# Attention on one Trainium2 core: ScalarE's store of a group's front rows moves to the next group, its two halves apart

## The chip, the cores and the metric

The kernel runs on 1 core of a Trainium2 chip. The metric is the device time of one execution in microseconds (us). The engines are named as in the profile: PE is TensorE, DVE is VectorE, ACT is ScalarE, POOL is GpSimd, SP is SyncE. PEld is PE's weight load.

## The reference

Three sublayers on x of 8 x 256 tokens with 256 numbers each: half a mixture of experts, an attention, and half a mixture of experts again, with the same expert weights.

```
x = x + 0.5 * ffn(layernorm(x), router, experts)
x = x + attention(layernorm(x), W_in, b_in, W_out, b_out, gamma, beta)
x = x + 0.5 * ffn(layernorm(x), router, experts)

attention(X):
    Xn = layernorm(X, gamma, beta)
    Q, K, V = split(Xn @ W_in + b_in)
    K, V = rotary(K), rotary(V)               # half of the columns
    A = sum over the 256 tokens of (K / |K|) * (V / |V|)
    A = 0.5 * A + 0.5
    return (A[:, None, :] * Q) @ W_out + b_out + X
```

The ffn takes the 4 best of 16 experts for each token. A has one value per batch and column, so the kernel scales the rows of W_out by it: one pair of scaled weights for each batch.

## The kernel before

The 2048 tokens lie in 16 tiles of 128 rows; four tiles are a group (NG = 4, GT = 4), so a group holds two batches. Every engine has its own program, and they meet only at semaphores. Each program is written out in order, and each engine runs its own in that order.

The attention stage (in this trace about 350 to 475 us) is one loop on each engine, with g as the group. It does three things at once: it ends the first ffn (DVE's `combine`, L1187, adds four weighted expert outputs to a tile of X), it does the attention, and it does the front of the second ffn for the group before: normalise the attention's result, turn it, take the router's logits, and store the normalised rows as two float16 halves for the later gather. What each engine issues for group g, for the steps that matter here:

- **PE** (L840 to L866): it turns the normalised rows of group g (L634), makes keys and values (L825), turns the front's rows of group g-1 (L634), makes the queries (L836), then `mix` (L794, the sum A into bank 4; it waits for DVE's `rkv`), then the front's router (L643; it waits for DVE's `amix`), then `project` (L809, L811; it waits for the scaled weights `aw`).
- **DVE** (L1275 to L1301): four times `rotate` (L1213 to L1222) with combines between, `norms_of` (L1229, L1231, which gives `rkv`), six combines of the next group's third and fourth tile (`combine_two` at L1287), `mixed` (L1238, which copies A out of bank 4 and gives `amix`), two more combines, the normalisation of the next group (`twice_normalised`, L1245 to L1259), `residual` (L1270, L1273; it waits for the projection), and the front's `normalise` (L913). In the last group (g = 3) there is no next group, and the combines are left out.
- **ACT** (L581 to L616): the two square roots for the next rows (`twice_normal_std`, L568, L569), copies of the turned rows (L589), the front's square root (L443), the copies of keys and values (L546, L552), the sums (L578), the front's turned rows (L470), the queries' copies (L611, two instructions into `qT`), `mix_weights` (L562, four instructions, the scaled weights `aw`; it waits for `amix`), `split_hi` (L450, the high half of a group's front rows, `xs` from `xn`), and `store_xn` (L454, the DMA of both halves to `xn_dram`; it waits for the low half).
- **POOL** (L401 to L418): four times the rotary's second product (L411) and one product of the other columns (L415), then `split_lo` (L346, the low half: `xn` minus `xs`, one instruction over 128 x 1024). It waits for `split_hi`.

The loop runs five times: the front of group g-1 is done in turn g, and turn 4 holds only the front of group 3. Nothing reads `xn_dram` before the gathers, which start at about 510 us.

Of the kernel before, what the change touches and what calls it, by code (L numbers as in the profile page):

```python
# [33 lines left out]
NG = NT // GT  # L34
# [52 lines left out]
def macaron_kernel(nc, x, consts, consts16, rbias, pweights, w_in, w_out, w_exp, bias, out):  # L87
# [11 lines left out]
    with ExitStack() as ctx:  # L99
# [148 lines left out]
        def front_slot(g):  # L248

            return 2 * (g % 2)  # L250
# [5 lines left out]
        def pwt(name):  # L256
            at, w = PW[name]
            return pw[:, at:at + w]
# [178 lines left out]
        def _(act):  # L437
            act.wait_ge(ones_set, 3)

            def std_of(s, count, b):  # L440

                act.wait_ge(s["var"], count)
                nc.scalar.activation(rstd[:, b, :], mv[:, b, :, 1], ACT.Sqrt, bias=epsc[:, 0:1]).then_inc(s["std"], 1)  # L443

            def split_hi(s, g, xb):

                act.wait_ge(s["xn"], g + 1)
                if g >= 2:
                    act.wait_ge(s["xn_stored"][g % 2], 16 * (g // 2))
                nc.scalar.activation(xs[:, g % 2, :, 0:D], xn[:, xb], ACT.Copy).then_inc(s["xhi"], 1)  # L450

            def store_xn(s, g):
                act.wait_ge(s["xlo"], g + 1)
                nc.scalar.dma_start(xn_v[:, g * GT:(g + 1) * GT, :], xs[:, g % 2]).then_inc(s["xn_stored"][g % 2], 16)  # L454
# [11 lines left out]
            def take_xnT(s, g, b, tb):  # L466

                for c in range(C):
                    act.wait_ge(s["xn_ps"], C * g + c + 1)
                    nc.scalar.activation(xnT[:, tb, c, :], bank[b + c][:, :], ACT.Copy).then_inc(s["xnT"], 1)  # L470
# [68 lines left out]
            def take_kv(s, g, t):  # L539

                n = g * GT + t
                act.wait_ge(s["kv_ps"], n + 1)
                if g >= 1:
                    act.wait_ge(s["kvprod"], GT * g)
                    act.wait_ge(s["kvpass"], GT * g)
                nc.scalar.activation(kv[:, t, :], bank[2 + n % 2][:, :], ACT.Copy).then_inc(s["kv"], 1)  # L546
                if t == 0 and g >= 1:
                    act.wait_ge(s["norm"], g)
                for m in range(2):
                    if n or m:  # L550
                        act.wait_ge(s["ssq"], 2 * n + m)
                    nc.scalar.activation(junk, bank[2 + n % 2][:, m * D:(m + 1) * D], ACT.Square,  # L552
                                         accum_out=ssq[:, t, m:m + 1]).then_inc(s["ssq"], 1)

            def mix_weights(s, g):

                act.wait_ge(s["amix"], g + 1)
                if g >= 1:
                    act.wait_ge(s["o_ps"], GT * g)
                for b in range(2):  # L560
                    for c in range(C):
                        m = nc.scalar.activation(aw[:, b, c, :], wout[:, c, :], ACT.Copy, scale=amix[:, b, c:c + 1])  # L562
                    m.then_inc(s["aw"], 1)

            def twice_normal_std(s, g):

                act.wait_ge(s["var"], g + 1)
                nc.scalar.activation(rstd[:, 0, :], mv[:, 0, :, 1], ACT.Sqrt, bias=epsc[:, 0:1]).then_inc(s["std"], 1)  # L568
                nc.scalar.activation(rstd[:, 1, :], mv[:, 0, :, 1], ACT.Sqrt, bias=epsc[:, 1:2],  # L569
                                     scale=1.0 + EPS).then_inc(s["std"], 1)  # L570

            def add_normalised(s, g):

                act.wait_ge(s["xn"], g + 1)
                act.wait_ge(s["shift"], g + 1)
                for t in range(GT):
                    n = g * GT + t
                    nc.scalar.activation(X[:, n, :], X[:, n, :], ACT.Identity, bias=shift[:, g % 2, 1, t:t + 1],  # L578
                                         scale=shift[:, g % 2, 0, t:t + 1]).then_inc(s["xsum"], 1)

            def attention(s, front):  # L581
                for g in range(NG + 1):
                    if g < NG:
                        twice_normal_std(s, g)
                        if g >= 1:
                            act.wait_ge(s["q_ps"], C * g)
                        for c in range(C):
                            act.wait_ge(s["xn_ps"], C * g + c + 1)
                            nc.scalar.activation(xnT[:, 0, c, :], bank[c][:, :], ACT.Identity,  # L589
                                                 bias=pwt("beta")[:, c:c + 1],  # L590
                                                 scale=pwt("gamma")[:, c:c + 1]).then_inc(s["xnT"], 1)
                    if g >= 1:
                        std_of(front, g, 2)
                    if g < NG:
                        for t in range(GT):
                            take_kv(s, g, t)
                        act.wait_ge(s["ssq"], 2 * GT * (g + 1))
                        if g >= 1:
                            act.wait_ge(s["rkv"], g)
                        nc.scalar.activation(nrm[:, :, :], ssq[:, :, :], ACT.Sqrt).then_inc(s["norm"], 1)  # L600
                        add_normalised(s, g)
                    if g >= 1:
                        if g >= 2:
                            act.wait_ge(front["logit_ps"], g - 1)
                        take_xnT(front, g - 1, 0, 1)
                    if g < NG:
                        for c in range(C):
                            act.wait_ge(s["q_ps"], C * g + c + 1)
                            if g >= 1:
                                act.wait_ge(s["o_ps"], GT * g)  # L610
                            nc.scalar.activation(qT[:, c, :], bank[5 + c][:, :], ACT.Identity,  # L611
                                                 bias=pwt("bq")[:, c:c + 1]).then_inc(s["qT"], 1)
                        mix_weights(s, g)
                    if g >= 1:
                        split_hi(front, g - 1, front_slot(g - 1))
                        store_xn(front, g - 1)  # L616

            act.wait_ge(pw_in, 48)
            ffn_front(ffn[0])
            tile_loop(ffn[0])  # L620
            attention(att, ffn[1])
            weights_exp(ffn[1])
            tile_loop(ffn[1])
# [762 lines left out]
```

## Time and profile before

| | us |
|---|---|
| median of 3 runs | 767.74 |
| lowest and highest | 767.16, 768.23 |
| profiled execution | 765.71 |
| its span, first to last instruction | 763.8 |
| mean granted clock of PE, share of full | 0.857 |

Busy over the span: PE 569.6 us, DVE 544.3 us, POOL 368.5 us, ACT 326.9 us. Most of that is the two expert loops. Of the stage that the change touches, the timeline is what tells most: one line for each instruction, or for a run of instructions of one source line, with start and duration, and in brackets how long the engine was idle before it and what let it go. Several instructions in one line are marked xN, and the duration is then that of them all. A start can be a little ahead of the end of the instruction in front.

### The profile page before, as it was taken

What the parts mean: (1) busy time and instruction counts of PE and PEld (TensorE: products, weight loads), DVE (VectorE), ACT (ScalarE), POOL (GpSimd) and SP (SyncE); (2) the same over time, 40 slices, a digit from 0 to 9 for tenths busy, and PEclk for the clock granted to TensorE, in tenths of its full rate; (3) what the DMA queues carried; (4) which work ended last, traced back from release to release, by engine and by line L of the source; (5) the groups of instructions that cost most, each with busy time, mean ns of one, the idle gap of its engine ahead of it and who ended that gap; (6) DMA issues with size and microseconds to landing.
All of it is one profiled execution on the core that took longest, in us unless ns stands there. A gap on an engine that the chain in (4) does not pass through costs nothing.

```text
span 763.8 us, 13176 instructions
## 1 busy us (share of the span) xinstructions
PE 569.6 (75%) x3302; PEld 358.7 (47%) x3346; DVE 544.3 (71%) x1506; ACT 326.9 (43%) x828; POOL 368.5 (48%) x390
## 2 busy tenths in 40 slices
PE   0872333999999999944789895439999999999800
PEld 0871211566656565622446654114566656665500
DVE  3789994777776777735887764975777777777567
ACT  0433441555555555531564572004555555555400
POOL 0410003577777777730222222355777777777500
PEclk9986555999999999985898896558999999999955
DMA  9690004576667676735311001016667666768378
GB/s 324 223 377 2 0 1 125 138 151 158 151 153 159 148 161 149 152 120 184 111 55 56 28 0 56 1 26 133 153 149 161 148 159 150 154 160 143 102 260 297
DMA packets 117876, 102.67 MB, mean 134 GB/s; under 512 B 92790, under 2 KB 101127, under 8 KB 117808
## 3 DMA queue, kind: packets, MB, share of 16 engines
q1 hardware_dynamic: 98288, 56.04, 27.1%
q0 software_dynamic: 15296, 41.60, 21.7%
q10 hardware_dynamic: 4224, 4.19, 1.7%
q8 instruction: 34, 0.56, 0.3%
q14 instruction: 34, 0.28, 0.1%
HBM read 54.00 MB, written 27.08 MB: 106 GB/s over the span
## 4 chain that ended last, share of the span: by engine, by line
PE 43%; DVE 23%; POOL 11%; issue 10%; DMA 10%; ACT 2%; SPq 1%; DVEq 0%; POOLq 0%; ACTq 0%
PE bank L745 18%; PE bank L766 9%; POOL y_dram L371 6%; POOL work L364 5%; PE bank L733 4%; DVE X L1187 4%; DVE wexp L989 4%; DVE work L1105 3%; PE bank L754 3%; DVE work L1108 3%; DMA work<-y_dram 3%; PE bank L643 3%; DMA work<-xn_dram,gidx 3%; DMA work<-work 3%; PE bank L634 2%
## 5 line engine op out<-in xcount | busy, mean ns | idle before, releaser
L745 PE MATMUL bank<-wexp,work 128*128 x948 | 235.0, 385 | 23.5 <-DMA work<-work 20.5
L364 POOL DMA_INDIRECT work<-xn_dram,gidx x158 | 154.7, 979 | 140.7 <-DVE gidx L1135 86.9
L371 POOL DMA_INDIRECT y_dram<-work,sidx x158 | 157.8, 999 | 63.9 <-issue 41.2
L1156 DVE TENSOR_SCALAR work<-bank,cols 128x256 f32<-128x256 f32 x158 | 85.9, 544 | 116.0 <-ACT work L497 110.6
L497 ACT ACTIVATE work<-bank,cols 128x256 f32<-128x256 f32 x158 | 75.0, 475 | 159.5 <-ACT cols L504 88.2
L745 PEld LDWEIGHTS bank<-wexp,work 128*128 128x128 f16 x948 | 93.1, 98 | 103.9 <-issue 21.3
L766 PE MATMUL bank<-wexp,work 128*128 x948 | 131.4, 274 | 5.2 <-DVE work L1169 5.1
L766 PEld LDWEIGHTS bank<-wexp,work 128*128 128x128 f16 x948 | 81.8, 97 | 30.4 <-issue 8.3
L733 PE MATMUL bank<-biases,pick 128*128 128x256 bf16 (+1 forms) x276 | 88.9, 322 | 0.0
L520 ACT ACTIVATE work<-bank,cols 128x256 f32<-128x256 f32 x158 | 74.9, 474 | 23.8 <-PE bank L766 8.8
L1158 DVE SCALAR_TENSOR_TENSOR work<-bank,cols,work 128x256 f32<-128x256 f32 x158 | 76.5, 484 | 5.6
L1169 DVE SCALAR_TENSOR_TENSOR work<-bank,cols,work 128x256 f16<-128x256 f32 x158 | 75.4, 478 | 3.0 <-ACT work L513 3.0
L513 ACT ACTIVATE work<-bank,cols 128x256 f16<-128x256 f32 x158 | 73.8, 467 | 0.0
L1163 DVE SCALAR_TENSOR_TENSOR work<-work 128x256 f32<-128x256 f32 x158 | 67.3, 426 | 5.5
L754 PE MATMUL bank<-cst,work 128*128 128x128 f32 x316 | 60.3, 273 | 0.0
L754 PEld LDWEIGHTS bank<-cst,work 128*128 128x128 f32 x316 | 44.3, 141 | 29.8
L720 PE MATMUL bank<-work 128*128 128x80 f16 x128 | 29.2, 250 | 37.1 <-DVE work L1108 30.6
L504 ACT ACTIVATE cols<-table 128x6 f32 x158 | 31.4, 199 | 49.3 <-DVE sidx L1146 48.9
L634 PE MATMUL bank<-cst,xn 128*128 128x128 f32 x96 | 16.9, 335 | 42.4 <-DVE xn L913 24.3
L1187 DVE SCALAR_TENSOR_TENSOR X<-work,wk,X 128x256 f32<-128x256 f32 x88 | 39.9, 511 | 11.7 <-DMA work<-y_dram 11.5
L346 POOL TENSOR_TENSOR xs<-xn,xs 128x1024 f16<-128x1024 f32 x8 | 17.0, 2128 | 60.6 <-ACT xs L450 60.6
L411 POOL TENSOR_TENSOR work<-work,cst 128x256 f32<-128x256 f32 x16 | 12.6, 787 | 69.2 <-ACT work L546 67.6
(157 smaller groups left out, 671.5 us busy)
## 6 DMA issues: line engine op xcount, KB each, us to landing
work<-y_dram SPq DMA_DIRECT2D x22, 512.0 KB, 4.1
wexp<-in_w_exp SPq DMA_DIRECT2D x14, 768.0 KB, 8.1
yc<-y_dram SPq DMA_DIRECT2D x10, 512.0 KB, 4.3
xn_dram<-xs ACTq DMA_DIRECT2D x8, 512.0 KB, 3.2
work<-xn_dram,gidx POOLq DMA_INDIRECT x158
work<-work SPq DMA_TRANSPOSE x158
y_dram<-work,sidx POOLq DMA_INDIRECT x158
X<-in_x SPq DMA_DIRECT2D x4, 512.0 KB, 6.9
```

Source lines behind the costliest of these rows:

```text
L364: nc.gpsimd.indirect_dma_start(out=xg[:, j % UNROLL, :], out_offset=None, in_=xn_dram, in_offset=bass.IndirectOffsetOnAxis(ap=gidx[:, j:j ...
L371: nc.gpsimd.indirect_dma_start(out=y_dram, out_offset=bass.IndirectOffsetOnAxis(ap=sidx[:, j:j + 1], axis=0), in_=yb[:, j % UNROLL, :], in ...
L497: nc.scalar.activation(sig[:, j % 2], bank[j % GRING][:, 0:HID], ACT.Sigmoid, scale=cols[:, j % CRING, T_ALPHA:T_ALPHA + 1]).then_inc(s["s ...
L513: nc.scalar.activation(hT[:, j % 2, 0].rearrange("p c n -> p (c n)"), bank[4 + j % 2][:, 0:D], ACT.Copy, scale=cols[:, j % CRING, T_HID:T_ ...
L520: nc.scalar.activation(yb[:, j % UNROLL], bank[6 + j % 2][:, 0:D], ACT.Copy, scale=cols[:, j % CRING, T_Y:T_Y + 1]).then_inc(s["y"], 1)
L733: nc.tensor.matmul(acc, pick[:, bass.ds(e, 1)].to_broadcast([P, P]), biases[:, at:at + w], start=True, stop=False)
L745: mm = nc.tensor.matmul(acc, xT[u][:, x, c, :], expert(w, e, c * GU, GU), start=False, stop=(c == C - 1 and (x, w) == PARTS[-1]))
L754: mm = nc.tensor.transpose(bank[4 + j % 2][:, c * P:(c + 1) * P], hid[j % HRING][:, c * P:(c + 1) * P], ident)
L766: mm = nc.tensor.matmul(acc, hT[:, j % 2, h, c, :], expert(w, e, C * GU + c * D, D), start=False, stop=(c == C - 1 and (h, w) == PARTS[-1]))
L1156: V.tensor_scalar(up[:, b], gu[:, HID:GU], col(T_ULIM), col(T_UNLIM), ALU.min, ALU.max).then_inc(s["up"], 1)
L1158: V.scalar_tensor_tensor(prod[:, b], gu[:, 0:HID], col(T_LIM), up[:, b], ALU.min, ALU.mult).then_inc(s["prod"], 1)
L1169: V.scalar_tensor_tensor(hT[:, j % 2, 1].rearrange("p c n -> p (c n)"), bank[4 + j % 2][:, 0:D], cols[:, j % CRING, T_HID:T_HID + 1], hT[: ...
```

## The change

In ACT's attention loop three calls change places. `split_hi` of group g-1 now stands ahead of `mix_weights` of group g, directly behind the queries' copies, where before it stood behind them both. `store_xn` is taken away from `split_hi` and issued in the next turn, behind the copies of the turned rows (L589) and ahead of the front's square root. The store of the last group stands behind the loop.

```diff
                                                  scale=pwt("gamma")[:, c:c + 1]).then_inc(s["xnT"], 1)
+                    if g >= 2:
+                        store_xn(front, g - 2)
                     if g >= 1:
                         std_of(front, g, 2)
...
                             nc.scalar.activation(qT[:, c, :], bank[5 + c][:, :], ACT.Identity,
                                                  bias=pwt("bq")[:, c:c + 1]).then_inc(s["qT"], 1)
-                        mix_weights(s, g)
                     if g >= 1:
                         split_hi(front, g - 1, front_slot(g - 1))
-                        store_xn(front, g - 1)
+                    if g < NG:
+                        mix_weights(s, g)
+                store_xn(front, NG - 1)
```

No other engine's program changes, and no instruction is added or taken away. Line numbers of the changed kernel are 2 or 3 higher from L592 on.

ACT's order in turns 1 and 2, from the sums (L578) to the next group's square roots (L568, L569): `att_buf<-bank,pw` are the queries' copies, `att_buf<-wout,amix` the scaled weights, `xs<-xn` is the high half and `xn_dram<-xs` the store.

```order
 L578 ACTIVATE X<-X,shift 128x256 x3
 L470 ACTIVATE xnT<-bank 128x512 [waits ffn1_xn_ps] x2
-L611 ACTIVATE att_buf<-bank,pw 128x512 [waits att_o_ps,att_q_ps] x2
+L613 ACTIVATE att_buf<-bank,pw 128x512 [waits att_o_ps,att_q_ps] x2
+L450 ACTIVATE xs<-xn 128x4x256 [waits ffn1_xn]
 L562 ACTIVATE att_buf<-wout,amix 128x256 [waits att_o_ps,att_amix]
 L562 ACTIVATE att_buf<-wout,amix 128x256 x3
-L450 ACTIVATE xs<-xn 128x4x256 [waits ffn1_xn]
-L454 DMA xn_dram<-xs 128x4x512 [waits ffn1_xlo]
 L568 ACTIVATE rstd<-mv,epsc 128x4 [waits att_var]
```

The high half moved from behind the scaled weights to ahead of their wait for `amix`, and the store with its wait for POOL's low half left the place ahead of L568.

ACT in turn 2, around the front's square root (L443), with the store's new place:

```order
 L569 ACTIVATE rstd<-mv,epsc 128x4
 L589 ACTIVATE xnT<-bank,pw 128x512 [waits att_xn_ps,att_q_ps]
 L589 ACTIVATE xnT<-bank,pw 128x512 [waits att_xn_ps]
+L454 DMA xn_dram<-xs 128x4x512 [waits ffn1_xlo]
 L443 ACTIVATE rstd<-mv,epsc 128x4 [waits ffn1_var]
 L546 ACTIVATE work<-bank 128x512 [waits att_kvpass,att_kvprod,att_kv_ps]
```

The store now stands between the turned rows' copies and the front's square root.

ACT at the end of turn 3, the last with scaled weights:

```order
-L611 ACTIVATE att_buf<-bank,pw 128x512 [waits att_o_ps,att_q_ps] x2
+L613 ACTIVATE att_buf<-bank,pw 128x512 [waits att_o_ps,att_q_ps] x2
+L450 ACTIVATE xs<-xn 128x4x256 [waits ffn1_xn_stored0,ffn1_xn]
 L562 ACTIVATE att_buf<-wout,amix 128x256 [waits att_o_ps,att_amix]
 L562 ACTIVATE att_buf<-wout,amix 128x256 x3
-L450 ACTIVATE xs<-xn 128x4x256 [waits ffn1_xn_stored0,ffn1_xn]
 L454 DMA xn_dram<-xs 128x4x512 [waits ffn1_xlo]
 L443 ACTIVATE rstd<-mv,epsc 128x4 [waits ffn1_var]
```

Here the store keeps its neighbour behind it, and only the high half changed its place.

## Rows read from the trace of the kernel before

**Rows 1.** The chain that ended last, shares of the whole span by engine.

```profile
PE 43%; DVE 23%; POOL 11%; issue 10%; DMA 10%; ACT 2%; SPq 1%; DVEq 0%; POOLq 0%; ACTq 0%
```

**Rows 2.** Waits, 370 to 480 us: total us, times, longest.

```profile
ACT rstd L568 <- POOL xs L346: 5.3, 2, 2.6
```

**Rows 3.** Timeline of ACT, turn 1: start, duration, instruction, idle before.

```profile
397.97 1.25 ACT L611 ACTIVATE att_buf<-bank,pw 128x512 f32<-128x512 f32 x2
402.49 1.71 ACT L562 ACTIVATE att_buf<-wout,amix 128x256 f32<-128x256 f32 x4 [3.27 <-DVE amix L1238]
404.10 1.04 ACT L450 ACTIVATE xs<-xn 128x1024 f16<-128x1024 f32 x1
407.37 0.37 ACTq L454 DMA_DIRECT2D xn_dram<-xs  x1
407.79 0.30 ACT L568 ACTIVATE rstd<-mv,epsc 128x4 f32<-128x4 f32 x1 [2.64 <-POOL xs L346]
```

**Rows 4.** Timeline of DVE, turn 1.

```profile
399.85 0.18 DVE L1231 RECIPROCAL rkv<-rkv 128x4 f32<-128x4 f32 x1
399.95 2.43 DVE L1187 SCALAR_TENSOR_TENSOR X<-yc,wk,X 128x256 f32<-128x256 f32 x6
402.30 0.16 DVE L1238 TENSOR_SCALAR amix<-bank 128x4 f32<-128x4 f32 x1
...
408.30 0.20 DVE L1245 RECIPROCAL rstd<-rstd 128x8 f32<-128x8 f32 x1 [3.98 <-ACT rstd L569]
408.64 1.38 DVE L1251 TENSOR_SCALAR xn<-X,mv,rstd 128x256 f32<-128x256 f32 x4
```

**Rows 5.** Timeline of PE, turn 1: mix, router, projection, next group's turned rows.

```profile
400.09 1.95 PE L794 MATMUL bank<-rkv,work 128*128 128x1 f32 x16 [2.38 <-DVE rkv L1231]
402.51 3.44 PE L643 MATMUL bank<-pw,xnT 128*128 128x16 f32 x16 [0.48 <-DVE amix L1238]
...
405.95 1.91 PE L811 MATMUL bank<-att_buf 128*128 128x256 f32 x4
...
410.65 1.03 PE L811 MATMUL bank<-att_buf 128*128 128x256 f32 x4
411.52 1.04 PE L634 MATMUL bank<-cst,xn 128*128 128x128 f32 x8
```

**Rows 6.** Timeline of POOL: the low half in the first ffn's front, and in turn 1.

```profile
20.47 2.12 POOL L346 TENSOR_TENSOR xs<-xn,xs 128x1024 f16<-128x1024 f32 x1 [18.66 <-ACT xs L450]
...
405.22 2.12 POOL L346 TENSOR_TENSOR xs<-xn,xs 128x1024 f16<-128x1024 f32 x1 [9.52 <-ACT xs L450]
```

**Rows 7.** Timeline of DVE: the front's normalisation, beside POOL's low half and without it.

```profile
21.19 2.74 DVE L913 TENSOR_SCALAR xn<-X,mv,rstd 128x256 f32<-128x256 f32 x4
...
443.27 1.38 DVE L913 TENSOR_SCALAR xn<-X,mv,rstd 128x256 f32<-128x256 f32 x4
```

**Rows 8.** Timeline of DVE and POOL, turns 1 and 2: combines beside POOL's products.

```profile
390.19 2.25 DVE L1187 SCALAR_TENSOR_TENSOR X<-work,wk,X 128x256 f32<-128x256 f32 x4
...
418.42 0.48 DVE L1187 SCALAR_TENSOR_TENSOR X<-yc,wk,X 128x256 f32<-128x256 f32 x1
418.47 0.92 POOL L411 TENSOR_TENSOR work<-work,cst 128x256 f32<-128x256 f32 x1 [0.64 <-ACT work L546]
...
418.81 0.86 DVE L1187 SCALAR_TENSOR_TENSOR X<-work,wk,X 128x256 f32<-128x256 f32 x1
```

**Rows 9.** Timeline of ACT and DVE, turn 2: queries' copies and amix.

```profile
426.19 1.25 ACT L611 ACTIVATE att_buf<-bank,pw 128x512 f32<-128x512 f32 x2
...
430.51 0.15 DVE L1238 TENSOR_SCALAR amix<-bank 128x4 f32<-128x4 f32 x1
```

**Rows 10.** Timeline of ACT and PE, turn 3.

```profile
455.69 1.71 ACT L562 ACTIVATE att_buf<-wout,amix 128x256 f32<-128x256 f32 x4 [0.40 <-DVE amix L1238]
...
457.70 0.37 PE L809 MATMUL bank<-biases,pick 128*128 128x256 bf16 x1
```

**Rows 11.** Busy time by stretch; columns: engines' busy us and instructions, PE clock, DMA.

```profile
402.80:409.30 6.50, 6.50 (x25) 5.68 (x26) 2.35 (x12) 2.83 (x7) 2.12 (x1) 0.50 0.41 134
```

## The prediction, made before the changed kernel was run

> **What bounds the kernel now.** I read the chain that ended last first, then the waits of the attention stage, then the timeline of each engine in one turn of it. The chain puts 43% of the span on PE, 23% on DVE and 2% on ACT [rows 1]. So an idle ACT costs nothing by itself; it costs only where PE or DVE wait for it in the end. The waits of the stage name the stall that the change takes away: ACT stands for 5.3 us in two turns until POOL has made the low half, and DVE's L1245 stands behind that, 3.98 us in turn 1 [rows 2, 4]. The timeline has to tell whether anybody waits for DVE behind that.
>
> In turn 1 it goes like this. ACT ends the queries' copies at 397.97 + 1.25 = 399.22 and idles 3.27 us until `amix`. It scales the weights until 404.20, makes the high half until 405.14, waits 2.64 us for POOL, issues the store, and takes the square root at 407.79 [rows 3]. DVE gives `rkv` at 400.03, runs six combines in 2.43 us, copies A at 402.30, later idles 3.98 us for the square roots, and has the next group's rows normalised at 408.64 + 1.38 = 410.02 [rows 4]. PE waits for `rkv`, mixes until 402.04, idles 0.48 us until `amix`, and from 402.51 on runs router and projection without a gap; it turns the next group's rows at 411.52 [rows 5]. That is 1.50 us behind the moment they were ready. **So the stall at ACT is covered by PE's router and projection.** What PE did wait for in this turn is DVE: first `rkv`, then the combines that stand ahead of `amix`. The mix was done at 402.04; `amix` came at 402.46 because six combines ended only at 402.38 [rows 4, 5].
>
> **The change part by part.**
>
> The stall removed. Without it L568 can follow the scaled weights, which end at 404.20 [rows 3], so it starts up to 3.6 us earlier than 407.79, and so are the rows normalised. PE cannot use them, since it turns them behind the projection, which ends at 411.5 [rows 5]. DVE's residual needs the projection as well. Gain on the path: 0, with the 1.50 us above as the slack that hides it. Turn 2 has the same order, turn 3 has no next group to normalise.
>
> The high half moved ahead. L450 takes 1.04 us [rows 3]. In turns 1 and 2 it goes into the idle time ahead of `amix` (3.27 us), so on ACT it costs nothing. In turn 3 that idle time is only 0.40 us: ACT is free at 455.69 - 0.40 = 455.29, the high half would end at 456.33, and the first half of the scaled weights (two of four, 1.71 / 2 = 0.86 us) would be there at about 457.2 where it is there at 456.55 now. PE asks for it at 457.70 [rows 10]. Cost 0, with 0.5 us to spare.
>
> The store moved. It is one DMA issue of 0.37 us [rows 3] ahead of the front's square root in turns 2 and 3; at the most 2 x 0.37 us if the root or the keys were waited for at once. I take 0: ACT waits for PE's keys and values behind it, and the issue lies in that wait. The stored rows are read only by the gathers, which come behind this stage and the routing. No other queue is passed: SP's and POOL's order stay.
>
> What the move wakes. POOL's low half waits for the high half. It starts 0.08 us behind it (405.14, then 405.22) and runs 2.12 us [rows 3, 6]. Today that falls where DVE idles for the square roots, 404.3 to 408.30 [rows 4]. After the change the high half ends at about 399.12 + 1.04 = 400.16, so POOL starts at about 400.24, **into the six combines ahead of `amix`**, the first of which has started at 399.95. The question is what a POOL instruction of this kind does to DVE.
>
> Rows say a lot. In the first ffn's front the same POOL instruction ran from 20.47 to 22.59; DVE's four L913, begun at 21.19, took 2.74 us where they take 1.38 alone [rows 6, 7]. The excess of 1.36 us is the time from 21.19 to POOL's end: DVE stood until POOL was done. For a combine there is a pair with a shorter POOL instruction: POOL's product asked at 418.47, while a combine that takes 0.48 us was running; the next one, begun at 418.81, took 0.86 and ended 0.28 us behind POOL's end at 419.39 [rows 8]. So POOL gets in between two combines, and the next combine runs only behind it.
>
> So in turn 1: the first combine moves its data until about 400.37, POOL runs until about 400.37 + 2.12 = 402.49, the second combine ends at 402.49 + 0.28 = 402.77, and four more at 2.43 / 6 = 0.40 us each end at 404.35. They ended at 402.38. `amix` is 1.97 us later. PE's router waits for it and all of the projection, the next group's turned rows, keys and values stand behind the router. In the next turn `rkv` hangs on these keys through `rotate`, so the delay is carried on in full. Turn 2 repeats it: the queries' copies end at 427.44, POOL would start at 428.46, and the combines run until `amix` at 430.51 [rows 9]. In turn 3 there are no combines, and in turn 4 the high half keeps its place. Sum: 2 x 1.97 = **+3.9 us**.
>
> A rule of the Trainium skill bears on this ("SBUF — State Buffer", section "Who interferes with whom"): a VectorE instruction with two inputs in SBUF shares a port with a GpSimd instruction that reads SBUF, and whoever issues first keeps it for the whole instruction. By that rule the block would be as long as POOL's instruction, which is the sum above; a reading as shared bandwidth would give the first rival below. The rows on L913 side with the rule, and those on the combine do for an instruction of 0.6 us.
>
> The clock of PE. From 402.80 to 409.30 it is granted half its clock [rows 11], behind the wait for `rkv` and the mix; a step of the projection takes 1.91 us then and 1.03 at the full clock [rows 5]. The later router moves against this stretch. If the clock came back at the same time as now, 2 us less work would run at half, and a turn would lose about 1.0 us instead of 2.0. If it came back so late that all four steps run at half, a turn would lose 2 x 0.88 = 1.8 us more than 2.0. I take the middle, no net change, since both ends are about as near, and keep the ends for the range: +2.0 for two turns at the good end, +3.9 + 1.8 = +5.7 if one of them loses so much, and +7.6 if both do.
>
> **The rivals.**
>
> 1. The combine and POOL share instead of blocking. Four combines beside POOL's short products take 2.25 us [rows 8] where four take 4 x 0.40 = 1.62 by the run of six [rows 4], a stretch of 1.39. If the six were only stretched like that, a turn would lose 0.39 x 2.43 = 0.95 us: +1.9 us, 769.6. For it: the only rows on a combine are with POOL instructions of under 1 us. Against it: the end of 0.86 lies exactly one data pass behind POOL's end [rows 8].
>
> 2. No change within what can be told: the port gives DVE precedence over a POOL instruction that comes second, so that the low half waits until the combines are through; or the clock takes all of it back. POOL is nowhere waited for closely after the change. Then 767.7. Against it: POOL did get in between two combines [rows 8].
>
> 3. Faster: the stall is on the path after all. Its place is L1251, and the point from which it decides is the slack of 1.50 us between the rows being ready and PE turning them [rows 4, 5]. With router and projection at the full clock PE would be through about 6.50 / 2 = 3.3 us earlier [rows 11], the slack would be gone, and each of two turns would give back 3.3 - 1.5 = 1.8 us of the stall if POOL did not disturb: -3.6 us, 764.1. Against it: PE stood at half clock there, and the change does nothing that keeps PE busier ahead of the router.
>
> That the change doesn't do what it says is excluded for the order on ACT, which is shown as compiled.
>
> **How the numbers follow.** The profiled execution took 765.71 us and the median of three runs is 767.74. The sum is a difference inside the profile: 765.71 + 3.9 = 769.6 for a profiled execution, and on the median 767.74 + 3.9 = 771.6, which is my forecast. Chances: the full block on the path, with whatever the clock adds, 0.72; the share, 0.12; no change, 0.12; faster, 0.04. The bound of what can be told from no change is 0.2%, 1.5 us. The full block lies over it nearly always (0.70 of 0.72), the share mostly (0.10 of 0.12). So slower 0.80, same 0.16, faster 0.04. The range reaches down to 768.7, below what the share gives (769.6) and as far as the clock giving back 1.0 us in each turn and a little more, and up to 773.8, the full block with the clock lost in one turn; a tenth is left out at each end.
>
> **What the next profile would show.** If I am right, POOL's L346 in turns 1 and 2 starts about 0.3 us behind `rkv`, the six combines take about 4.4 us instead of 2.43, PE's idle time ahead of the router in these turns is about 2.5 us instead of 0.5, ACT has no wait for POOL ahead of L568, and DVE's wait ahead of L1245 falls from 4.0 us to about half a microsecond. The stage is some 4 us longer and nothing else has moved. I would be wrong if the six combines still took 2.5 us, or if they took 4.4 and the router started as early as before, or if PE's half-clock stretch in turns 1 to 3 ended differently by more than 2 us in all.

## The result

The changed kernel is slower. Eight runs of each were timed side by side:

| | before | after |
|---|---|---|
| median, us | 767.45 | 771.48 |
| lowest and highest, us | 766.44, 768.31 | 769.09, 774.07 |
| profiled execution, us | 765.71 | 770.39 |
| its span, us | 763.8 | 768.5 |

The ratio is 1.0060, with a 95% interval of 1.0040 to 1.0079: +4.6 us, between +3.1 and +6.1. The two medians by themselves differ by 4.0 us, which lies inside that interval. The forecast was 771.6.

The waits of the changed kernel, 370 to 485 us, answer to [rows 2]. Columns: total us, times, longest.

```profile
ACT att_buf L562 <- DVE amix L1241: 13.3, 3, 5.0
...
PE bank L646 <- DVE amix L1241: 4.6, 3, 2.3
...
DVE rstd L1248 <- ACT rstd L569: 1.7, 3, 0.6
```

ACT's wait for POOL ahead of L568, 5.3 us before, has no line any more, and DVE's wait for the square roots is 1.7 us in three turns where one turn alone had 3.98 [rows 4]. So the change does what it says. What came in its place is the second line: PE's router (L646, L643 before) waits 4.6 us for `amix`, where it waited 0.48 + 0.38 + 0.26 = 1.1 us before.

The timeline of DVE and POOL in turns 1 and 2 shows why. It answers to [rows 4, 6, 9].

```profile
400.37 0.18 DVE L1234 RECIPROCAL rkv<-rkv 128x4 f32<-128x4 f32 x1
400.47 4.30 DVE L1190 SCALAR_TENSOR_TENSOR X<-yc,wk,X 128x256 f32<-128x256 f32 x6
404.69 0.15 DVE L1241 TENSOR_SCALAR amix<-bank 128x4 f32<-128x4 f32 x1
...
430.81 0.45 DVE L1190 SCALAR_TENSOR_TENSOR X<-work,wk,X 128x256 f32<-128x256 f32 x1
431.18 2.35 DVE L1190 SCALAR_TENSOR_TENSOR X<-yc,wk,X 128x256 f32<-128x256 f32 x1
433.45 0.47 DVE L1190 SCALAR_TENSOR_TENSOR X<-work,wk,X 128x256 f32<-128x256 f32 x1
```

```profile
400.77 2.13 POOL L346 TENSOR_TENSOR xs<-xn,xs 128x1024 f16<-128x1024 f32 x1 [4.54 <-ACT xs L450]
...
431.12 2.13 POOL L346 TENSOR_TENSOR xs<-xn,xs 128x1024 f16<-128x1024 f32 x1 [4.54 <-ACT xs L450]
```

The six combines take 4.30 us, where they took 2.43. In turn 2 the single combines are seen: the second took 2.35 us, the others 0.45 to 0.47. It was begun at 431.18 and ended at 433.53, 0.28 us behind POOL's end at 433.25. One combine stands for the whole of POOL's instruction, and POOL's instruction loses nothing (2.13 us against 2.12).

PE in the same turns, which answers to [rows 5]:

```profile
400.60 2.25 PE L797 MATMUL bank<-rkv,work 128*128 128x1 f32 x16 [2.37 <-DVE rkv L1234]
404.89 3.59 PE L646 MATMUL bank<-pw,xnT 128*128 128x16 f32 x16 [2.04 <-DVE amix L1241]
...
414.17 1.04 PE L637 MATMUL bank<-cst,xn 128*128 128x128 f32 x8
...
430.95 1.95 PE L797 MATMUL bank<-rkv,work 128*128 128x1 f32 x16 [2.37 <-DVE rkv L1234]
435.24 3.59 PE L646 MATMUL bank<-pw,xnT 128*128 128x16 f32 x16 [2.34 <-DVE amix L1241]
...
444.70 1.04 PE L637 MATMUL bank<-cst,xn 128*128 128x128 f32 x8
```

From `rkv` to the router's start it was 402.51 - 400.03 = 2.48 us before. It is 404.89 - 400.55 = 4.34 us now, and 435.24 - 430.90 = 4.34 us in turn 2: 1.86 us more in each. The rest of a turn, from the router's start to the next group's turned rows, was 411.52 - 402.51 = 9.01 us in turn 1 and is 414.17 - 404.89 = 9.28; in turn 2 it is 444.70 - 435.24 = 9.46, and it was 8.63 us by these two lines of the kernel before:

```profile
430.73 3.60 PE L643 MATMUL bank<-pw,xnT 128*128 128x16 f32 x16 [0.38 <-DVE amix L1238]
...
439.36 1.04 PE L634 MATMUL bank<-cst,xn 128*128 128x128 f32 x8
```

That is 0.27 and 0.83 us more, and it lies in steps that ran longer at the lower clock. The table of the half-clock stretches (engines' busy us, then the granted clock, the third number from the end) answers to [rows 11], with the stretches taken from end to end. First the kernel before, turns 1 and 2, then the changed one:

```profile
402.71:409.52 6.81, 6.81 (x26) 5.78 (x26) 2.66 (x12) 2.92 (x7) 2.12 (x1) 0.50 0.43 139
430.02:436.84 6.82, 6.44 (x27) 5.72 (x27) 2.68 (x12) 3.14 (x7) 2.12 (x1) 0.50 0.06 18
```

```profile
402.08:412.32 10.24, 8.20 (x32) 7.03 (x32) 6.41 (x21) 2.19 (x6) 0.82 (x1) 0.50 0.16 53
432.80:443.02 10.22, 7.88 (x29) 6.70 (x30) 6.25 (x22) 2.19 (x6) 0.45 (x1) 0.50 0.01 2
```

PE is at half its clock (1.2 of 2.4 GHz) for 10.2 us in each of the two turns, where it was 6.8 us before; over 2 us of each longer stretch PE is idle. Together: 2 x 1.86 + 0.27 + 0.83 = 4.8 us, against 4.7 us between the spans; what else differs (+0.5 us ahead of these turns, -0.6 us behind them) cancels. The turn without combines, turn 3, did not change its length.

### The profile page after: what moved, and what is told of

Its sections match the earlier page's. It is cut to its first block, busy times and chain, and to the rows that moved or that the text cites. A ratio compares the mean times of both kernels' runs of the same rounds, so it can differ in the third digit from the quotient of the medians.

```text
span 768.5 us, 13176 instructions
## 1 busy us (share of the span) xinstructions
PE 569.7 (74%) x3302; PEld 359.2 (47%) x3346; DVE 548.7 (71%) x1506; ACT 326.5 (42%) x828; POOL 368.6 (48%) x390
## 4 chain that ended last, share of the span: by engine, by line
PE 56%; DVE 24%; DMA 8%; issue 8%; POOL 1%; ACT 1%; SPq 1%; DVEq 0%; POOLq 0%; ACTq 0%
PE bank L748 26%; PE bank L769 13%; PE bank L736 5%; DVE X L1190 4%; PE bank L757 4%; DVE wexp L992 4%; DVE work L1108 3%; DVE work L1111 3%; PE bank L646 2%; DMA work<-y_dram 2%; DMA work<-work 2%; DMA work<-xn_dram,gidx 2%; PE bank L637 1%; PE bank L828 1%; PE bank L814 1%
## 5 line engine op out<-in xcount | busy, mean ns | idle before, releaser
L736 PEld LDWEIGHTS bank<-biases,pick 128*128 x316 | 30.8, 98 | 23.8 <-issue 14.4
```

The source lines that it names most:

```text
L736: nc.tensor.matmul(acc, pick[:, bass.ds(e, 1)].to_broadcast([P, P]), biases[:, at:at + w], start=True, stop=False)
```

## Experiments

In each comparison the kernels ran on one chip with runs of the kernel before between them. Its median was 768.82 us beside the first four and 766.41 us beside the last four, so the ratios are what is to be compared.

### One half of the change at a time

**The store alone** (`e1_store_alone`). In the changed kernel the high half goes back behind the scaled weights; the store stays one turn later.

```diff
-                    if g >= 1:
-                        split_hi(front, g - 1, front_slot(g - 1))
                     if g < NG:
                         mix_weights(s, g)
+                    if g >= 1:
+                        split_hi(front, g - 1, front_slot(g - 1))
```

> The store is issued one turn later as in the changed kernel, but the high half stays behind the scaled weights, as before. Theory (the low half's block of the six combines ahead of amix is the whole cost): POOL's low half starts about 1 us behind the scaled weights again, so the six combines take 2.43 us and the time is that of before, 0 us, within 0.7 us; ACT's wait for POOL ahead of L568 is gone all the same, and DVE's idle time ahead of the next rows' reciprocal falls from 4.0 to about 0.5 us. Rival A (the moved store or the loss of the pacing by ACT's stall costs): +2 to +4 us as in the changed kernel. Rival B (the stall was on the path): -3 us or more.

Measured: 768.37 us, ratio 0.9986 (0.9967 to 1.0004), no change that can be told. DVE and POOL in turn 1:

```profile
402.24 2.43 DVE L1190 SCALAR_TENSOR_TENSOR X<-yc,wk,X 128x256 f32<-128x256 f32 x6
404.82 0.16 DVE L1241 TENSOR_SCALAR amix<-bank 128x4 f32<-128x4 f32 x1
...
408.07 0.20 DVE L1248 RECIPROCAL rstd<-rstd 128x8 f32<-128x8 f32 x1 [1.23 <-ACT rstd L569]
408.42 2.57 DVE L1254 TENSOR_SCALAR xn<-X,mv,rstd 128x256 f32<-128x256 f32 x4
```

```profile
407.74 2.12 POOL L346 TENSOR_TENSOR xs<-xn,xs 128x1024 f16<-128x1024 f32 x1 [9.76 <-ACT xs L450]
```

The six take 2.43 us again. The stall is gone here too: DVE idles 1.23 us ahead of the reciprocal, not 3.98 (0.5 was expected; ACT now makes the high half ahead of the square roots). POOL's low half runs beside the next rows' normalisation and stretches it from 1.38 to 2.57 us. Neither the gain of 2.7 us nor the loss of 1.2 us reaches the time. So the stall that the change removes was covered, and so is a block by POOL behind `amix`.

**The high half alone** (`e2_high_alone`). The high half ahead of the scaled weights as changed, the store directly behind them in its own turn.

```diff
                     if g < NG:
                         mix_weights(s, g)
+                    if g >= 1:
+                        store_xn(front, g - 1)
...
-                    if g >= 2:
-                        store_xn(front, g - 2)
...
-                store_xn(front, NG - 1)
```

> The high half stands ahead of the scaled weights as in the changed kernel, but the store stays in its turn, directly behind the scaled weights. Theory (block by the low half): six combines in turns 1 and 2 take about 4.3 us each, and the time is that of the changed kernel, +3.9 us over before (+3 to +5). Rival A (the moved store costs): 0 us.

Measured: 771.46 us, ratio 1.0041 (1.0021 to 1.0061), +3.2 us with +1.6 to +4.7. It is slower like the changed kernel, and in its timeline the six combines take what they take there:

```profile
402.37 4.30 DVE L1189 SCALAR_TENSOR_TENSOR X<-yc,wk,X 128x256 f32<-128x256 f32 x6
```

The loss comes with the high half's new place alone.

### The block itself: taken away, moved, doubled

**POOL held** (`e3_low_held`). ACT as changed; POOL waits with the low half.

```diff
                     if g >= 1:
+                        if g + 1 < NG:
+                            pool.wait_ge(s["xn"], g + 2)
                         split_lo(front, g - 1, front_slot(g - 1))
```

> The changed kernel, but in turns 1 and 2 POOL waits ahead of the low half until DVE has normalised the next group's rows (signal xn), so it does not run beside the combines. ACT's order is untouched. Theory: the six combines take 2.43 us again, the router starts 0.5 us behind the mix, and the time is that of before, 0 us within 0.7 us. Rival (anything else in ACT's new order costs, such as the high half read by ACT beside the combines, or later scaled weights): stays at +2 to +4 us.

Measured: 769.07 us, ratio 1.0002 (0.9984 to 1.0020). The loss is gone with ACT's order untouched. DVE and POOL in turn 1:

```profile
401.87 2.44 DVE L1192 SCALAR_TENSOR_TENSOR X<-yc,wk,X 128x256 f32<-128x256 f32 x6
...
408.63 2.11 DVE L1264 SCALAR_TENSOR_TENSOR shift<-mv,rstd 128x4 f32<-128x4 f32 x1
```

```profile
408.59 2.12 POOL L346 TENSOR_TENSOR xs<-xn,xs 128x1024 f16<-128x1024 f32 x1 [10.97 <-DVE xn L1256]
```

The low half still hits an instruction of DVE, one over 4 elements that takes 0.16 us otherwise and 2.11 here. Behind it DVE waits for the projection anyway, so nobody pays.

**`amix` earlier** (`e4_amix_early`). The changed kernel, POOL not held, but DVE copies A behind two of the combines.

```diff
-                        after = combine_two(before, (g + 1) * GT + 2, range(TOP_K - 1))
+                        after = combine_two(before, (g + 1) * GT + 2, range(1))
                     mixed(s, g)
                     if g + 1 < NG:
-                        combine_two(before, (g + 1) * GT + 2, range(TOP_K - 1, TOP_K), after)
+                        combine_two(before, (g + 1) * GT + 2, range(1, TOP_K), after)
```

> The changed kernel, but DVE copies A out of the bank (amix) behind two of the combines instead of six; the four others follow it. POOL's low half still blocks DVE for 2.1 us in turns 1 and 2. Theory (the block costs by making amix late): the first two combines end about 2.8 us behind rkv, so amix comes about 0.4 us later than before instead of 1.9, and the time is +0.8 us over before, about 3 us under the changed kernel. Rival (the block costs wherever it falls, since DVE's whole work bounds the turn): +3.9 us, no better than the changed kernel.

Measured: 769.41 us, ratio 1.0013 (0.9994 to 1.0033), +1.0 us. DVE in turn 1:

```profile
400.88 2.72 DVE L1190 SCALAR_TENSOR_TENSOR X<-yc,wk,X 128x256 f32<-128x256 f32 x2
403.52 0.15 DVE L1241 TENSOR_SCALAR amix<-bank 128x4 f32<-128x4 f32 x1
403.59 2.45 DVE L1190 SCALAR_TENSOR_TENSOR X<-yc,wk,X 128x256 f32<-128x256 f32 x6
```

DVE is blocked as long as in the changed kernel, two combines in 2.72 us. Only `amix` no longer stands behind four more of them: from `rkv` (400.97) to the router's start (403.73) it is 2.76 us, 0.28 more than before, where the changed kernel has 4.34. Most of the loss is gone. The interval of the time overlaps that of the high half alone (1.0021 to 1.0061), so it is the profile that parts the two. The block costs by what waits behind it, not by DVE's own total.

**The dose doubled** (`e5_low_twice`). The changed kernel with the low half's instruction once more on POOL in turns 1 and 2.

```diff
+                            nc.gpsimd.tensor_tensor(xs[:, (g - 1) % 2, :, D:2 * D], xn[:, front_slot(g - 1)],
+                                                    xs[:, (g - 1) % 2, :, 0:D], ALU.subtract).then_inc(low_once, 1)
+                            pool.wait_ge(low_once, g)
                         split_lo(front, g - 1, front_slot(g - 1))
```

> The changed kernel, with the low half computed twice over on POOL in turns 1 and 2 (the same 2.12 us instruction once more, its result unused), so the dose of the suspected cause is doubled. Theory (POOL's instruction blocks the combines for its whole length): the six combines take about 4.3 + 2.0 = 6.3 us, amix is another 2 us later in each of two turns, and the time is about 4 us over the changed kernel, +8 us over before. Rival (the block is a share or a one-time cost per turn): +4 to +5.5 us over before.

Measured: 774.14 us, ratio 1.0111 (1.0085 to 1.0137), +8.5 us with +6.5 to +10.5. DVE in turns 1 and 2:

```profile
401.38 6.17 DVE L1196 SCALAR_TENSOR_TENSOR X<-yc,wk,X 128x256 f32<-128x256 f32 x6
...
433.71 2.35 DVE L1196 SCALAR_TENSOR_TENSOR X<-yc,wk,X 128x256 f32<-128x256 f32 x1
435.99 2.34 DVE L1196 SCALAR_TENSOR_TENSOR X<-work,wk,X 128x256 f32<-128x256 f32 x1
438.25 0.47 DVE L1196 SCALAR_TENSOR_TENSOR X<-yc,wk,X 128x256 f32<-128x256 f32 x1
```

Each low half stops one combine: 2.43, 4.30 and 6.17 us for none, one and two of them, 1.87 us for each. By the ratios that is 0, +4.6 (+3.2 in `e2`) and +8.5 us for two turns.

### What the freed time is good for

PE waits 2.4 to 2.8 us for `rkv` in each of the turns 0 to 2, since DVE has more to do ahead of it than PE. The moved store frees time on DVE behind `amix`. So in three kernels the four combines between the second and third `rotate` go behind `rkv`, in the place of the six, and the six go behind `amix`:

```diff
-                        if t < 2 and g + 1 < NG:
+                        if t < 1 and g + 1 < NG:
...
-                        after = combine_two(before, (g + 1) * GT + 2, range(TOP_K - 1))
+                        combine_two(before, (g + 1) * GT, range(2, TOP_K), after)
...
-                        combine_two(before, (g + 1) * GT + 2, range(TOP_K - 1, TOP_K), after)
+                        combine_two(before, (g + 1) * GT + 2)
```

`e6_combines_later_held` has this on the kernel with POOL held:

> The changed kernel with the low half held until the next rows are normalised, and with DVE's combines moved: in each turn the four combines that stood between the second and the third rotate now stand between rkv and amix in the place of the six, and those six stand behind amix with their last two. Theory (what bounds a turn is DVE's work ahead of rkv and amix, and the slack that ACT's wait had left behind amix is now free for it): rkv comes early enough that PE no longer waits 2.4 us for it, so 2.4 us in each of turns 0, 1 and 2 go, -7 us against before, up to -10 if PE's half-clock stretch gets shorter. Rival (PE, not DVE, bounds the turn, or the rows of the next group come late): 0 to -2 us.

`e7_combines_later_before` has it on the kernel before:

> The kernel before with the same move of DVE's combines, ACT and POOL as before. Here the low half (behind the scaled weights) would run beside the combines that now follow amix, and ACT's square roots wait for it. Theory: rkv is early as well, and the later rows are normalised at about amix + 8.7 us where PE asks at about amix + 9: -6 us against before, 0 to 1.5 us worse than with the low half held. Rival (ACT's wait comes onto the path once combines are moved behind amix): 3 us or more worse than with the low half held.

`e8_combines_later_after` has it on the changed kernel:

> The changed kernel with the same move of DVE's combines and POOL not held. The low half starts at the end of ACT's high half, which is now about when amix is out, so it blocks combines behind amix. Theory (the block costs only ahead of amix): as with the low half held, -7 us against before, within 1 us of it. Rival (the block costs wherever it falls): 4 us worse than with the low half held.

| | median, us | ratio to before | interval |
|---|---|---|---|
| `e6`, POOL held | 761.65 | 0.9930 | 0.9903 to 0.9957 |
| `e7`, on the kernel before | 759.42 | 0.9911 | 0.9887 to 0.9935 |
| `e8`, on the changed kernel | 761.64 | 0.9928 | 0.9901 to 0.9956 |

All three beat the kernel before, by 5.4, 6.8 and 5.5 us, and with it the changed one. Of `e6` and `e8` I expected -7 (up to -10 of `e6`), which lies just within their intervals; `e7`, of which I expected -6 and nothing better than `e6`, came out first. But the three cannot be told apart, since their intervals overlap widely. Waits of PE with POOL held (`e6`), 360 to 480 us:

```profile
PE bank L799 <- DVE rkv L1236: 2.1, 2, 1.3
...
PE bank L639 <- DVE xn L1256: 1.4, 1, 1.4
```

The wait for `rkv` fell from 7.6 us (2.80 + 2.38 + 2.38) to 2.1, but 1.4 us came back as a wait for the next group's rows, in turn 0. By these waits the gain is 4.1 us, and my -7 had left out both remainders. The measured 5.4 us (3.3 to 7.4) agrees with either, so what the rest is stays open. On the kernel before (`e7`) ACT still waits for POOL, and POOL's low half lies beside the combines behind `amix`:

```profile
403.16 0.20 DVE L1245 RECIPROCAL rstd<-rstd 128x8 f32<-128x8 f32 x1 [1.87 <-ACT rstd L569]
...
429.24 0.20 DVE L1245 RECIPROCAL rstd<-rstd 128x8 f32<-128x8 f32 x1 [1.87 <-ACT rstd L569]
```

PE then turned the next rows without a wait in turn 1 and 0.29 us late in turn 2. So the wait that the change removes is covered in turn 1, and in turn 2 its cover falls short by 0.29 us. In `e8` POOL started at 398.70 in turn 1, when the four combines ahead of `amix` were over (398.44), and at 424.29 in turn 2, when the fourth had not begun. That one then took 2.35 us, and the router waited 2.21 us for `amix`:

```profile
396.80 1.64 DVE L1190 SCALAR_TENSOR_TENSOR X<-work,wk,X 128x256 f32<-128x256 f32 x4
...
424.39 2.35 DVE L1190 SCALAR_TENSOR_TENSOR X<-work,wk,X 128x256 f32<-128x256 f32 x1
```

```profile
399.22 1.96 PE L646 MATMUL bank<-pw,xnT 128*128 128x16 f32 x16 [0.34 <-DVE amix L1241]
...
427.52 3.59 PE L646 MATMUL bank<-pw,xnT 128*128 128x16 f32 x16 [2.21 <-DVE amix L1241]
```

It still came out like the others in the median, so my statement for it held in time and only half in mechanism: whether the low half meets the last combine ahead of `amix` is decided by some tenths of a microsecond there.

## Why the prediction was right

The mechanism came as forecast, part by part, but for the clock. That 771.6 lies 0.1 us from the measured 771.48 is luck in part: the kernel before ran 0.3 us faster beside it than in the three runs that I added to, and the ratio gives +4.6 us and the spans +4.7 where the sum had +3.9.

**What bounds the turn.** Right. The stall at ACT was covered by router and projection. The store alone took it away and the time stayed (ratio 0.9986), and PE never waited for the next group's rows in the changed kernel.

**The high half wakes POOL into the combines.** Right, and no other cause is left that can be told: with the high half alone the loss is there (1.0041), with POOL held it is gone (1.0002), and with the low half doubled it is about twice as large (1.0111). The forecast for POOL's start was 0.2 to 0.3 us behind `rkv`; it was 400.77 against 400.55 and 431.12 against 430.90, 0.22 us both times.

**The size of the block.** 1.97 us a turn were forecast, 1.86 measured at PE and 1.87 at the combines. The 0.1 us lies ahead of POOL's end. I let POOL begin only when the first combine's data were through, so that it would end 2.54 us behind that combine's start (399.95 to 402.49). It began 0.30 us behind the start and ended 2.43 us behind it (400.47 to 402.90). From there to the last combine's end it was 1.87 us, against 1.86 in the sum.

**The rule of the Trainium skill** ("SBUF — State Buffer", section "Who interferes with whom") is that a VectorE instruction with two inputs in SBUF and a GpSimd instruction that reads SBUF shut each other out, and the one that comes second waits for the whole of the first. The traces agree: 2.35 us for one combine beside 2.13 us of POOL, and 2.34 for the next one beside a second POOL instruction. The reading as a share, my first rival, would have been 0.95 us a turn and is out. The rule speaks of who issues first. In all these turns DVE had a row of combines queued, and POOL's instruction began while the first of them was running and stopped the second. The rows on L913, which the prediction also reads for the rule, are of another form: a TENSOR_SCALAR with one tile and two numbers per row as inputs. They show a block, but the case of two tiles is shown only by the combines.

**The clock.** I had put its net effect at zero, between +1.8 and -1.0 us a turn. In the profiled execution it was +0.27 and +0.83, which is the term that I sized least well, by 1.1 us in all; the forecast of +3.9 lies within the measured +3.1 to +6.1 all the same. One of my signs of being wrong has come with it, a half-clock stretch that ends differently by more than 2 us in all: the two stretches are 3.4 us longer each. The sign was badly chosen, since PE is idle in over 2 us of each of them, and the low clock costs nothing there. Nor do the runs show that the block lengthens the stretch. With the store alone (`e1`), where no combine was stopped, turn 1 had a stretch of 10.2 us too, and 9.99 us from the router's start to the next group's turned rows, where turn 2 had 9.01:

```profile
403.68:413.92 10.24, 9.99 (x37) 8.53 (x37) 7.27 (x22) 3.03 (x7) 2.12 (x1) 0.50 0.16 51
```

```profile
405.04 3.59 PE L646 MATMUL bank<-pw,xnT 128*128 128x16 f32 x16 [0.25 <-DVE amix L1241]
...
415.03 1.04 PE L637 MATMUL bank<-cst,xn 128*128 128x128 f32 x8
```

With the low half doubled (`e5`) the same distance was 9.02 and 10.09 us. So the 1.1 us is what one execution of each kernel differed by, and its cause stays open. Steps 2 and 3 of turn 2's projection show where the clock's time lies: the second took 1.33 us before (the first line, of the kernel before) and 1.91 after, and the third, 1.03 before, took 1.21 (the kernel after, second fence).

```profile
436.25 1.33 PE L811 MATMUL bank<-att_buf 128*128 128x256 f32 x4
```

```profile
440.76 1.91 PE L814 MATMUL bank<-att_buf 128*128 128x256 f32 x4
...
442.68 1.21 PE L814 MATMUL bank<-att_buf 128*128 128x256 f32 x4
```

**The high half ahead of the scaled weights in turn 3, and the store's issue.** Both were put at zero. Turn 3 ran 23.90 us from turned rows to the projection's end (444.70 to 468.60) where it ran 23.88 (439.36 to 463.24). The store's issue lies ahead of the front's square root at 415.25 and 445.78, and ACT's first copy of keys and values came 3.3 us behind it both times.

Two of the prediction's figures are off by a little and carry nothing: POOL's end lies 1.40 us behind 21.19, not 1.36, and the clock lost in both turns would give +7.5, not +7.6.

## What to carry to other kernels

Before an instruction is moved into an engine's idle time, look at what it releases on the other engines, and where that will lie. Here one engine's earlier copy released a GpSimd instruction that reads SBUF, and it stopped VectorE for its whole length just ahead of the value that TensorE waits for; the same block some microseconds later cost nothing that can be told (ratio 0.9986). A wait that heads a list is worth removing only if the trace shows the late engine's consumer waiting behind it; in this kernel it was worth more to move VectorE's work from ahead of what PE waits for to behind it.

## What I had not expected of the hardware

- A small instruction of VectorE stands as long as a large one: one over 4 elements in each row took 2.11 us beside POOL's 2.12 where it takes 0.16 (`e3`).
- The copy of A (`amix<-bank`), which reads a bank and not SBUF, was not stopped: in turn 1 of `e8` it took 0.15 us at 399.02, while POOL's low half ran from 398.70 to 400.83.
- GpSimd's instruction is hardly slowed by the VectorE instructions that it stops: it took 2.13 to 2.19 us with combines waiting and 2.12 without. Only in `e7` did it take 2.38, in two turns. In turn 2 it began 0.09 us behind a combine (425.81, then 425.90), and a wait for that combine would explain it, which was not tested.
- The changed kernel's runs lie further apart: 769.09 to 774.07 us, 5.0 us, where those of before lie within 1.9 us in the same comparison. On the next chip the kernel before had a spread of 6.7 us itself, over 35 runs, so no run here shows that the change is its cause. This stays open.
- For the store alone beside the moved combines, of which I expected -7 to -8 us against before, there is no measured time. Whether the 0.29 us of turn 2 in `e7` can be had back by it stays open as well.
